# Small input transfers merged, count rows aligned, four turned tiles spread over three PSUM banks, and row products moved from VectorE to GpSimd and ScalarE

**Trace summary.** The page is one execution under the profiler, slowest core; times in us unless marked ns, Lnnn a source line. Parts: engine busy times, 40 slices in busy tenths (PEclk is TensorE's granted clock), DMA queues, the critical chain, the costliest instruction groups (busy, mean ns, idle before and its releaser), DMA issues.

```text
span 224.0 us, 3321 instructions
## 1 busy us (share of the span) xinstructions
PE 216.5 (97%) x1140; PEld 172.0 (77%) x1140; DVE 167.0 (75%) x273; ACT 84.5 (38%) x160; POOL 97.9 (44%) x126
## 2 busy tenths in 40 slices
PE   8899799999999999999999999999999999999995
PEld 6456578677877788887888888888888888888884
DVE  6788999699999934877999999997764852262223
ACT  3289998554436230143136232341243211340000
POOL 8533665605344539991218366553654215000000
PEclk9999999999999999999999999999999999999999
DMA  5899500534300011344453525323206000002222
GB/s 147 303 394 396 223 1 0 97 94 136 70 31 1 3 44 51 97 133 148 106 178 94 148 65 166 92 96 100 89 3 187 0 0 0 3 3 93 94 94 94
DMA packets 15938, 22.81 MB, mean 102 GB/s; under 512 B 2224, under 2 KB 9392, under 8 KB 15792
## 3 DMA queue, kind: packets, MB, share of 16 engines
q1 hardware_dynamic: 15056, 22.18, 31.3%
q10 hardware_dynamic: 864, 0.40, 0.7%
HBM read 15.23 MB, written 7.34 MB: 101 GB/s over the span
## 4 chain that ended last, share of the span: by engine, by line
PE 79%; DVE 10%; DMA 7%; ACT 1%; issue 1%; SPq 1%; POOLq 0%; DVEq 0%
PE bank L901 16%; PE bank L903 16%; PE bank L902 16%; PE bank L1063 13%; PE bank L912 11%; DMA xs<-in_x 4%; PE bank L923 3%; DVE ohL L629 2%; PE bank L979 2%; DMA u_sb<-u_dram 2%; DVE g_scr L667 2%; DVE ohW L633 1%; DVE uh L676 1%; DMA u_dram<-u_col 1%; DVE hT_lo L698 1%
## 5 line engine op out<-in xcount | busy, mean ns | idle before, releaser
L440 POOL TENSOR_TENSOR A<-A,stage 128x296 f16 x33 | 26.2, 793 | 29.3 <-ACT stage L539 25.7
L1063 PE MATMUL bank<-A,h_lo 128*128 128x512 f32 x64 | 25.3, 396 | 0.0
L1063 PE MATMUL bank<-A,h_hi 128*128 128x512 f32 x64 | 25.2, 394 | 0.0
L901 PE MATMUL bank<-V_hi,pT_hi 128*128 128x512 f32 x64 | 25.0, 391 | 0.0
L902 PE MATMUL bank<-V_lo,pT_hi 128*128 128x512 f32 x64 | 24.9, 390 | 0.0
L903 PE MATMUL bank<-V_hi,pT_lo 128*128 128x512 f32 x64 | 24.9, 389 | 0.0
L901 PE MATMUL bank<-hT_hi,GT_hi 128*128 128x512 f32 x64 | 24.9, 389 | 0.0
L902 PE MATMUL bank<-hT_lo,GT_hi 128*128 128x512 f32 x64 | 24.9, 389 | 0.0
L903 PE MATMUL bank<-hT_hi,GT_lo 128*128 128x512 f32 x64 | 24.9, 389 | 0.0
L629 DVE TENSOR_TENSOR ohL<-bank,lo_b 128x1024 bf16<-128x1024 bf16 x33 | 22.5, 681 | 0.9 <-PE bank L923 0.8
L497 ACT ACTIVATE h2f<-xs,nmr,rstd 128x512 f32<-128x512 f32 x8 | 6.5, 816 | 36.6 <-POOL nmr L419 36.6
(11 more groups left out here) (138 smaller groups left out, 499.8 us busy)
## 6 DMA issues: line engine op xcount, KB each, us to landing
turned_dram<-turned SPq DMA_DIRECT2D x32, 128.0 KB, 2.3
pT_f<-turned_dram SPq DMA_DIRECT2D x8, 512.0 KB, 3.3
xs<-in_x SPq DMA_DIRECT2D x4, 512.0 KB, 9.1
out_dram<-o_sb SPq DMA_DIRECT2D x7, 256.0 KB, 2.0
wv_raw<-in_wv SPq DMA_DIRECT2D x1, 1024.0 KB, 12.3
wk_rows<-in_wk SPq DMA_DIRECT2D x1, 1024.0 KB, 13.2
wq_rows<-in_wq SPq DMA_DIRECT2D x1, 1024.0 KB, 12.3
rows_dram<-rows_tn SPq DMA_DIRECT2D x16, 64.0 KB, 1.9
```

The lines of the kernel that those rows point to most:

```text
L440: nc.gpsimd.tensor_tensor(part, f(part), stage[q % STAGES][:, :, :], ALU.add).then_inc(added, 1)
L901: mm(out, lhs[0][a], rhs[0][b], start=(first and k == 0), stop=False)
L1063: last = mm(bank[AGG_BANK[n]][:, :], h2[hl][:, h, m * P:(m + 1) * P], A[:, h, half * HALF:(half + 1) * HALF], start=(h == 0 and hl == 0), ...
```

**Starting point.**

- median of three runs: 225.2 us (224.81, 225.2, 226.13)
- the profiled execution's own time: 225.79 us
- its span in the profile: 224.0 us
- TensorE busy in the span: 216.5 us (97%)
- VectorE, ScalarE, GpSimd busy: 167.0, 84.5, 97.9 us
- TensorE clock granted: 1.00 in every stretch

**Task.**

```python
edge_index = stack([src, dst])
h = maximum(layernorm(x), 0)
q, k, v = h @ Wq + bq, h @ Wk + bk, h @ Wv + bv
adj = zeros((N, N)).at[src, dst].set(1.0)
a = q @ k.T / sqrt(512)
a = a * adj + (1 - adj) * NEG              # NEG = -1e6
x = x + softmax(a) @ v
h = maximum(layernorm(x), 0)
agg = segment_sum(h[src], dst, N) / maximum(degree(dst), 1)
x = x + (h + alpha * (agg @ W.T + b))
```

**Patch.** The transfers of `mid`, `src` and `dst` become one, issued by ScalarE, and those of `bq`, `bk` and `alpha` become another. The rows of A begin at a multiple of 64 bytes. The turned tiles T0 to T3 go to banks 6, 2, 6 and 3 in place of bank 6 alone. The product of each row tile with u is an elementwise multiplication by GpSimd and a sum by ScalarE, in place of one operation of VectorE. The lists of steps of all engines are new, and small tiles have other places.

```diff
-PAD = 20
+PAD = 24
...
-PE_ORDER = ("Mk0 Mk1 bb c3 M0 c2 M1 T0 c1 M2 c1 T1 c1 M3 c1 T2 c1 T3 c2 G0 G1 c1 G2 G3 c1 V0 c1 V1 c2 V2 c2 V3 c1 V4 V5 c2 "
-            "V6 c2 G4 c3 G5 c2 G6 c2 V7 c2 G7")
-ACT_ORDER = ("sum0 sum1 sq0 k0 k1 sq1 k2 sum2 sum3 k3 M0 rows0 k4 rows1 T0 sq2 sq3 k5 M1 T1 k6 rows2 k7 M2 k8 T2 rows3 M3 k9 "
-             "T3 sum4 sum5 wv0 sq4 k10 sq5 wv1 sum6 sum7 sq6 rows4 sq7 rows5 G0 k11 k12 G1 rows6 G2 k13 k14 rows7 T4 G3 V0 "
-             "V1 k15 k16 V2 k17 k18 k19 T5 V3 T6 V4 k20 k21 T7 k22 k23 V5 k24 V6 G4 k25 k26 G5 k27 k28 G6 k29 k30 V7 k31 G7 "
-             "k32")
-DVE_ORDER = ("o3 bb o4 M0 o2 T0 o1 M1 T1 o2 T2 M2 M3 o1 T3 gsum o1 usum wv0 turn4 wv1 G0 o1 G1 dot0 o2 turn5 G2 o1 dot1 o1 "
-             "turn6 G3 T4 V0 dot2 o1 V1 turn7 dot3 V2 T5 o1 dot4 o1 T6 V3 o2 T7 dot5 V4 o3 dot6 V5 o2 V6 o3 dot7 G4 o1 G5 G6 "
-             "V7 G7")
-POOL_ORDER = ("mean0 add0 norm0 add1 mean1 add2 norm1 add3 add4 add5 add6 add7 mean2 add8 add9 norm2 mean3 norm3 add10 add11 "
-              "add12 add13 add14 add15 add16 add17 add18 add19 add20 add21 add22 add23 add24 add25 add26 add27 add28 add29 "
-              "add30 add31 add32")
+PE_ORDER = ("Mk0 Mk1 c2 M0 c2 M1 bb M2 c2 T0 T1 M3 c2 T2 c1 T3 G0 c1 G1 c2 G2 c1 G3 c2 V0 c2 V1 c1 V2 c2 V3 c2 V4 c2 V5 c2 "
+            "V6 c1 G4 c2 G5 c2 G6 c1 V7 c1 G7")
+ACT_ORDER = ("sum0 sum1 sum2 sum3 k0 k1 sq0 sq1 k2 sq2 k3 M0 sq3 rows0 rows1 k4 M1 T0 T1 M2 rows2 k5 M3 rows3 T2 k6 sum4 "
+             "sum5 T3 k7 sum6 sq4 sum7 sq5 wv0 k8 k9 rows4 wv1 k10 G0 k11 k12 k13 rows5 G1 G2 k14 G3 sq6 k15 sq7 V0 k16 dot0 "
+             "dot1 rows6 k17 k18 dot2 k19 V1 T4 rows7 k20 T5 k21 V2 k22 V3 dot3 T6 k23 V4 k24 dot4 k25 T7 k26 V5 dot5 dot6 "
+             "dot7 k27 k28 V6 k29 k30 G4 G5 G6 k31 V7 k32 G7")
+DVE_ORDER = ("o7 bb M0 o2 M1 T0 T1 M2 o1 M3 o1 T2 T3 usum o1 gsum o1 wv0 o3 G0 wv1 o1 turn4 G1 G2 o1 turn5 o1 G3 turn6 o2 V0 "
+             "o2 turn7 T4 o1 V1 T5 o1 V2 o1 T6 V3 o2 T7 V4 V5 o3 negc0 V6 o2 G4 G5 G6 V7 G7")
+POOL_ORDER = ("mean0 add0 mean1 norm0 add1 add2 norm1 add3 add4 add5 mean2 add6 add7 norm2 add8 add9 add10 add11 mean3 add12 "
+              "add13 mul0 add14 mul1 norm3 add15 mul2 add16 add17 add18 add19 mul3 mul4 add20 add21 mul5 add22 add23 mul6 "
+              "add24 add25 mul7 add26 add27 add28 add29 add30 add31 add32")
 TURNED = 4
+T_BANK = (6, 2, 6, 3)
...
+        at[0] += (-(at[0] + PAD * 4)) % 64
         r_A = region(NT * PITCH * 4)
...
-        r_e = region(4 * ET * 4)
-        src_i, dst_i = (place(n, [P, ET], I32, r_e + 4 * ET * i) for i, n in enumerate(("src_i", "dst_i")))
-        lo_b, key_b = (place(n, [P, ET, 2], BF16, r_e + 4 * ET * (2 + i)) for i, n in enumerate(("lo_b", "key_b")))
+        r_e = region(4 * ET * 4 + 4 * (NB + 7))
+        edges_i = place("edges_i", [P, 2 * ET + NB], I32, r_e)
+        src_i, dst_i, mid_i = edges_i[:, 0:ET], edges_i[:, ET:2 * ET], edges_i[:, 2 * ET:]
+        lo_b, key_b = (place(n, [P, ET, 2], BF16, r_e + 4 * ET * (2 + i) + 4 * (NB + 7)) for i, n in enumerate(("lo_b", "key_b")))
         dsum = place("dsum", [P, N], F32R, r_e)
...
+        vecs = small("vecs", [P, 2 * KD + 1], F32)
+        bqk = vecs[:, 0:2 * KD].rearrange("p (a k) -> p a k", a=2)
+        alpha = vecs[:, 2 * KD:2 * KD + 1]
...
-                    sp.dma_start(mid_i[:, :], mid_d.partition_broadcast(P)).then_inc(ld_mid, 16)
-                    sp.dma_start(src_i[:, :], src_d).then_inc(ld_edges, 16)
...
+            def row_product(n):
+
+                pool.wait_ge(relu, n + 1)
+                pool.wait_ge(u_back, 16)
+                if n >= 2:
+                    pool.wait_ge(dots, n - 1)
+                nc.gpsimd.tensor_tensor(uh[n % 2][:, :], h1[:, n, :], u_sb[:, :], ALU.mult).then_inc(products, 1)
...
+                elif step == "mul":
+                    row_product(n)
...
-            act.dma_start(dst_i[:, :], dst_d).then_inc(ld_edges, 16)
-            act.dma_start(bqk[:, 0, :], bq_d).then_inc(ld_bqk, 16)
-            act.dma_start(bqk[:, 1, :], bk_d).then_inc(ld_bqk, 16)
-            act.dma_start(alpha[:, :], alpha_d.partition_broadcast(P)).then_inc(ld_b, 16)
+            act.dma_start(edges_i[:, :], edges_d).then_inc(ld_edges, 16)
+            act.dma_start(vecs[:, :], vecs_d).then_inc(ld_bqk, 16)
...
+                elif step == "dot":
+                    act.wait_ge(products, n + 1)
+                    nc.scalar.activation(uh[n % 2][:, :], uh[n % 2][:, :], ACT.Copy, accum_out=c_f[:, n:n + 1]).then_inc(dots, 1)
...
-                        act.wait_ge(dots, n + 1)
+                        act.wait_ge(products, n + 1)
                         nc.scalar.activation(V[0][:, n, :], ps[:, :], ACT.Copy).then_inc(proj_hi, 1)
...
-                dve.wait_ge(ld_mid, 16)
-                link(nc.vector.tensor_tensor(win0[:, :, :], rel_i[:, :, :], bcast(mid_i[:, :], 2, BATCH), ALU.add))
...
-                elif step == "dot":
-
-                    dve.wait_ge(relu, n + 1)
-                    dve.wait_ge(u_back, 16)
-                    if n >= 2:
-                        dve.wait_ge(dots, n - 1)
-                    nc.vector.tensor_tensor_reduce(
-                        out=uh[n % 2][:, :], in0=h1[:, n, :], in1=u_sb[:, :], scale=1.0, scalar=0.0, op0=ALU.mult, op1=ALU.add,
-                        accum_out=c_f[:, n:n + 1]).then_inc(dots, 1)
-                    if n == NT - 1:
-                        dve.wait_ge(dots, NT)
-                        dve.wait_ge(bb_kept, 1)
-                        link(nc.vector.tensor_scalar(negc[:, :], c_f[:, :], bb[:, :], None, ALU.add))
-                        nc.vector.tensor_scalar(negc[:, :], negc[:, :], -1.0, NEG, ALU.mult, ALU.add).then_inc(c_ready, 1)
+                elif step == "negc":
+                    dve.wait_ge(dots, NT)
+                    dve.wait_ge(bb_kept, 1)
+                    link(nc.vector.tensor_scalar(negc[:, :], c_f[:, :], bb[:, :], None, ALU.add))
+                    nc.vector.tensor_scalar(negc[:, :], negc[:, :], -1.0, NEG, ALU.mult, ALU.add).then_inc(c_ready, 1)
...
-                    if n >= 1:
-                        pe.wait_ge(hT_lo, n)
+                    if n == 2:
+                        pe.wait_ge(hT_lo, 1)
+                    if n % 2:
+                        pe.wait_ge(proj_lo, n // 2 + 1)
                     for k in range(KD):
-                        last = nc.tensor.transpose(bank[6][:, k * P:(k + 1) * P], h1[:, n, k * P:(k + 1) * P],
+                        last = nc.tensor.transpose(bank[T_BANK[n]][:, k * P:(k + 1) * P], h1[:, n, k * P:(k + 1) * P],
                                                    ident[:, :])
                     last.then_inc(hT_ps, 1)
                 elif step == "Mk":
...
+                    if i in (4, 5):
+                        pe.wait_ge(hT_lo, 2 * (i - 3))
```

More of the change, by code:

```diff
@@ L70, in window @@
     return STEP * u
[L73 removed]
+assert PITCH % 16 == 0 and LEFT <= PAD and SPAN - LEFT <= PAD and NT * SPAN <= 512
 assert P * (SPAN // APART + 1) * (WIN // STEP + 1) < EXACT
[L86 to L97 removed]
+PE_ORDER = ("Mk0 Mk1 c2 M0 c2 M1 bb M2 c2 T0 T1 M3 c2 T2 c1 T3 G0 c1 G1 c2 G2 c1 G3 c2 V0 c2 V1 c1 V2 c2 V3 c2 V4 c2 V5 c2 "
+            "V6 c1 G4 c2 G5 c2 G6 c1 V7 c1 G7")
+ACT_ORDER = ("sum0 sum1 sum2 sum3 k0 k1 sq0 sq1 k2 sq2 k3 M0 sq3 rows0 rows1 k4 M1 T0 T1 M2 rows2 k5 M3 rows3 T2 k6 sum4 "
[3 rows of a table added]
+DVE_ORDER = ("o7 bb M0 o2 M1 T0 T1 M2 o1 M3 o1 T2 T3 usum o1 gsum o1 wv0 o3 G0 wv1 o1 turn4 G1 G2 o1 turn5 o1 G3 turn6 o2 V0 "
[3 more added lines that the diff above has]
+              "add24 add25 mul7 add26 add27 add28 add29 add30 add31 add32")
 TURNED = 4
+T_BANK = (6, 2, 6, 3)
 WARM = 6
@@ L119, with gnn_kernel @@
 NPROJ = len(PROJ)
-def gnn_kernel(nc, x_d, src_d, dst_d, mid_d, wqT_d, wkT_d, wk_d, wq_d, bqrow_d, bkrow_d, u_d, turned_d, rows_d, wv_d, wT_d, bq_d, bk_d, bv_d, b_d, alpha_d, out_d):
+def gnn_kernel(nc, x_d, edges_d, wqT_d, wkT_d, wk_d, wq_d, bqrow_d, bkrow_d, u_d, turned_d, rows_d, wv_d, wT_d, vecs_d, bv_d, b_d, out_d):
     with ExitStack() as ctx:
@@ L208, in gnn_kernel @@
                  for i in range(STAGES)]
-        mid_i, col_i = (place(n, [P, NB], I32, r_W1 + 15 * KB + 512 + 256 * i) for i, n in enumerate(("mid_i", "col_i")))
+        col_i = place("col_i", [P, NB], I32, r_W1 + 15 * KB + 512)
         past_w = place("past_w", [P, 1], F32, r_W1 + 15 * KB + 992)
@@ L223, in gnn_kernel @@
         wt_raw = place("wt_raw", [P, KD, D], F32, r_W1 + 8 * KB)
-        r_e = region(4 * ET * 4)
-        src_i, dst_i = (place(n, [P, ET], I32, r_e + 4 * ET * i) for i, n in enumerate(("src_i", "dst_i")))
-        lo_b, key_b = (place(n, [P, ET, 2], BF16, r_e + 4 * ET * (2 + i)) for i, n in enumerate(("lo_b", "key_b")))
+        r_e = region(4 * ET * 4 + 4 * (NB + 7))
+        edges_i = place("edges_i", [P, 2 * ET + NB], I32, r_e)
+        src_i, dst_i, mid_i = edges_i[:, 0:ET], edges_i[:, ET:2 * ET], edges_i[:, 2 * ET:]
```

(76 more changed lines are left out.)

**Effect.** The changed kernel takes 227.24 us (median of 4 runs, 227.08 to 227.42), the kernel before, timed beside it, 225.38 us. The ratio is 1.01, with a 95% interval of 1.0065 to 1.0136: about 1.9 us slower, where 2.6 us faster was forecast. The profiled span is 225.5 us, against 224.0 us.

What follows compares the result with a forecast made beforehand. TensorE was taken to set the end, with only its 3.7 us of waits before 70 us open to change. Terms of -1.3 - 0.8 - 0.3 - 0.2 = -2.6 us gave 222.6 us, between 221.0 and 224.7.

Steps and rivals of the forecast that it cites:

- the scores and everything behind them are not changed: TensorE from 70 us on, busy without a gap: no change, so only its 3.7 us of earlier waits can be won or lost.
- if the new order of the steps brings no waits of its own: Condition on the sum of -2.6 us, for TensorE's work ahead of the scores: the reordered steps add no waits.
- The turned tiles on three banks: Turns on banks 6, 2, 6, 3 take away most of one turn's 1.4 us wait on shared bank 6: -1.3 us.
- the 1.4 us wait for the low part: TensorE's wait in one turn for the low part of the turned tile before, as all four turns share bank 6.
- The relief of VectorE: VectorE, full from 50 to 60 us, loses eight products with u, 5.4 us, and 1.7 us of waiting: -0.8 us.
- waits for the low parts of G: TensorE's three waits, 1.0 us in all, for parts VectorE brings late; most should go with the products with u.
- The merged transfers: Two transfers fewer ahead of the later weight slices and x in SyncE's queue: -0.3 us of a 0.7 us wait.
- The 0.7 us wait for a slice: TensorE's wait for a weight slice before 70 us, of which 0.3 us was to go.
- The slower side: GpSimd waits for u, count additions queue; staging, counting and V's banks hold TensorE 1 us more than won: 226.2 us; slower 0.08.

**Why the prediction was wrong.**

**The main cause is where the tiles lie, and the prediction did not look there.** It said that the scores and everything behind them are not changed, so that only TensorE's idle time before 70 us counts: it put the pace of all later matmuls at no change, without a reason. The steps were not changed, but the addresses of their tiles were. Padding and aligning the matrix A of edge counts moved the tiles behind it by 288 bytes against the turned tiles hT and the products G and V ahead of it. The three-pass matmuls of attention and output, with one operand on each side, then started about 233 ns after the one before, not 226.7 ns. In the attention this is 192 x 6.4 ns = 1.2 us, and the output product grew by 0.5 us; the aggregation gave 0.2 us back. In G and V it is 16 x 0.05 us = 0.8 us, but waits hid most of it: once the distance was mended, as in the second run below, the scores of the changed kernel started only 0.2 us earlier. Two runs show it from both sides. One added line that moves the tiles behind A by 32 bytes made the kernel before take 227.37 us, against 225.07 us. The changed kernel with its 32 bytes put ahead of hT instead of ahead of A, so that only hT, G and V moved, took 225.69 us with 226.7 ns, against 227.24 us; the distance is then 256 bytes more than in the kernel before. Its ratio to the kernel before is then 1.0026 (0.9982 to 1.0069) and not 1.01 (1.0065 to 1.0136), and its profiled span 223.9 us and not 225.5 us, 1.5 us of the difference from the scores on.

What matters is the distance between the two operands. With all tiles moved by 32 bytes the kernel before took 224.93 us at 226.7 ns. Attention matmuls ran at 226.7 ns with the distance as before or 256 bytes more, and at about 233 ns with 32, 288, 320 and 384 bytes more. The distance before is itself a multiple of 256: from V to the first tile of pT it is 32,768 bytes of V, 34,048 of A, 16,384 of xs and 8,192 of the probabilities, 91,392 = 357 x 256. In the aggregation of the changed kernel the matmuls of the third row tile of A, whose distance had become a multiple of 256, fell from 233 to 227 ns. So these runs fit a rule of 256 bytes for attention and output, though not for all: the seventh row tile, also at a multiple, averaged 230.5 ns, and output matmuls of half width were faster off the multiple (116.7 ns, against 120.0 ns). Nothing shows why; a clash between the reads of the next weights and of the moving tile would look like this, but that was not tested. The page "TensorE: Matmul & The Clock Gate" of the Trainium skill, section "Step-by-step: what each phase is for", says that the moving operand and the weight load have independent read ports, so that loading the next weights takes no read bandwidth from the running matmul. A pace that depends on the distance between the two tiles does not fit full independence, and the measurement decides.

**The sum held only "if the new order of the steps brings no waits of its own", and this failed, for about as much as the distance cost.** With the distance mended in this way, the new orders and the moved products were still there, and the time was 225.69 us (1.0026 of the kernel before). With the merged transfers and the three banks but the old orders and the old products it was 223.89 us (0.9976). That is 1.8 us by the medians and 1.1 us by the ratios. The traces show where: from the end of the first products of the weights (about 11.5 us in both) to the first score TensorE took 69.9 us, not 67.7 us. Of these 2.2 us 1.3 us are longer waits of TensorE for ScalarE and VectorE (4.0 us, not 2.7 us); the rest is not traced. Which of the new orders, or whether the products on GpSimd, does that was not separated. Against the forecast of 222.6 us both costs count; against the kernel before, the gains from the transfers hid much of this one.

**The turned tiles on three banks, counted as 1.3 us, gave about 0.2 us.** The mechanism was seen rightly: the 1.4 us wait for the low part went away. But with that alone added to the merged transfers the kernel took 223.89 us (ratio 0.9976), against 224.21 us (0.9961) without: the medians and the ratios point different ways, and neither allows 1.3 us. In the traces the stretch up to the first score shrank from 67.9 to 67.7 us. The turn then waited 1.1 us for the rows of h from ScalarE. From 20 to 30 us VectorE and ScalarE are both nearly full (9.5 and 9.9 us), and the wait for one of them hid a wait for the other. In the changed kernel, with its new orders, ScalarE is busy for all of these 10 us and TensorE for 7.7 us of them, where it had 8.7 us with the old orders and three banks.

**The relief of VectorE, counted as 0.8 us, brought no gain that the traces show.** Leaving the eight products with u out altogether, with merged transfers and three banks, took the kernel from 223.89 to 223.67 us (ratio 0.9976 to 0.9955, within the intervals) and left the stretch up to the first score at 67.7 us. The prediction blamed them for waits for the low parts of G, 1.0 us in its profile. The same steps with all tiles moved by 32 bytes showed 0.4 us of them, and with the merged transfers and the banks 0.5 us stood both with and without the products. In the chain of waits of the changed kernel VectorE runs without a gap from 19.3 to 42.8 us but for a few hundredths, on one-hot tiles, low parts and the sums for u and g; the products began only at 41.7 us. Leaving the products out took VectorE from 10.0 to 8.3 us of work between 50 and 60 us, but TensorE was busy for all of these 10 us in both kernels.

**The merged transfers, counted as 0.3 us, were the one real gain, and that term was too small.** Alone they gave 0.9 us (224.21 against 225.07 us, ratio 0.9961, 0.9939 to 0.9983). In the traces it lies ahead of the end of the first products of the weights: the later weight slices took 7.9 us to land, not 8.4 us, and x 8.3 us, not 9.1 us. The 0.7 us wait for a slice is no measure of it: it was missing as well with the old transfers and all tiles moved by 32 bytes, and 0.5 us of it stood in a run with the merged ones.

**The slower side was named for the wrong reason.** GpSimd was to stall on u and hold back the counting. In the trace after, its products waited 2.4 us in all, for ScalarE's sums, and TensorE waited for none of the sums. TensorE's 1.4 us of waiting for copies of counts fell at 22.8 and 24.8 us, before the first product of GpSimd at 41.7 us. That the kernel came out slower all the same owes nothing to this way.

**What to carry to other kernels.**

A change that makes a tile longer or aligns it moves all tiles behind it; where matmuls take one operand from each side, compare the start-to-start time of untouched matmuls before and after, and keep the distance between the operands where it was (here, a multiple of 256 bytes was free, and 32 or 128 bytes beyond such a multiple cost 3% of each full-width matmul; 64 bytes beyond cost the attention and G as much, whose stationary operand lies behind A, but output and V, whose moving operand does, 1% or less). Read all stages of the trace for this, also those whose code the diff does not touch. And where two engines are full in one stretch, a wait taken away from one comes back as a wait for the other: size it by removing the work, not by the length of the wait.

**What the runs showed of the hardware beyond that.**

**GpSimd and VectorE stretch each other's work where both read the on-chip memory.** The subtraction that makes the low part of a turned tile from two tiles in SBUF, the on-chip memory, took 682 ns each before and 1046 ns after in the mean; the one that reads a PSUM bank for V did not change (683 and 681 ns). Groups of VectorE, 40 to 82 us, kernel after:

```profile
L733 DVE TENSOR_TENSOR V_lo<-bank,V_hi 128x512 fp32r<-128x512 f32 x8 | 5.4, 681 | 2.3 <-ACT V_hi L570 2.3
...
L706 DVE TENSOR_TENSOR hT_lo<-hT_f,hT_hi 128x512 fp32r<-128x512 f32 x4 | 4.2, 1046 | 0.0
```

The mean hides two kinds. Two of the four took 0.68 us as before. One took 1.62 us beside a product and then a count addition of GpSimd, and one 1.21 us beside a count addition. VectorE's rows, then GpSimd's:

```profile
55.67 1.62 DVE L706 TENSOR_TENSOR hT_lo<-hT_f,hT_hi 128x512 fp32r<-128x512 f32 x1
58.77 0.68 DVE L706 TENSOR_TENSOR hT_lo<-hT_f,hT_hi 128x512 fp32r<-128x512 f32 x1
61.90 1.21 DVE L706 TENSOR_TENSOR hT_lo<-hT_f,hT_hi 128x512 fp32r<-128x512 f32 x1
...
54.19 2.55 POOL L451 TENSOR_TENSOR uh<-h,u_sb 128x512 f32<-128x512 f32 x2
56.69 1.19 POOL L443 TENSOR_TENSOR A<-A,stage 128x296 f16 x1
...
61.83 0.73 POOL L443 TENSOR_TENSOR A<-A,stage 128x296 f16 x1
```

So it is not the products alone. Both slow subtractions ended 0.55 us after the GpSimd instruction that they had met (at 56.74 and 62.56 us), which fits a wait for its end and not slower work. In the kernel before such a pair met as well, and there GpSimd paid: the subtraction kept its 0.68 us, and the addition took 1.28 us instead of 0.73 us:

```profile
51.45 0.68 DVE L693 TENSOR_TENSOR hT_lo<-hT_f,hT_hi 128x512 fp32r<-128x512 f32 x1
...
51.43 1.28 POOL L440 TENSOR_TENSOR A<-A,stage 128x296 f16 x1 [0.23 <-POOL A L440]
```

The page "GPSIMD Engine Reference" of the Trainium skill, section "Key points", says that GpSimd shares its SBUF interfaces with VectorE, with contention where VectorE's instruction has two inputs in SBUF. The rows above agree: both tiles of the stretched subtraction lie in SBUF, and the one that kept its time reads a PSUM bank.

**A fall of the granted clock went with a longer time in the kernel before, not in the changed one.** In the profile of the changed kernel with the tiles behind A on multiples of 64 bytes the granted clock fell to 0.50, the lower level of 1.2 GHz, after TensorE had been busy for 0.92 and 1.11 us of two stretches of 2 us:

```profile
24.00:26.00 2.00, 0.92 (x14) 0.73 (x12) 2.00 (x5) 2.00 (x6) 0.05 (x1) 1.00 0.07 27
26.00:28.00 2.00, 1.11 (x6) 0.79 (x4) 2.00 (x5) 2.00 (x7) 0.96 (x2) 0.91 0.05 12
28.00:30.00 2.00, 2.00 (x6) 1.51 (x6) 1.93 (x5) 2.00 (x7) 1.02 (x3) 0.50 0.02 4
30.00:32.00 2.00, 2.00 (x15) 1.46 (x14) 1.97 (x6) 1.05 (x2) 1.76 (x3) 0.74 0.00 0
```

The first G product took from 27.12 to 31.55 us there, 4.4 us in place of 2.9 us, and yet the scores started at 81.74 us, as in the profile of the changed kernel itself, where the clock stayed at 1.00: what the clock took, TensorE did not have to wait later. The clock did not fall each time: in the changed kernel with the tiles ahead of A moved by 32 bytes TensorE was also busy for 0.92 and 1.11 us of these two stretches, and the clock stayed at 1.00. The timed runs agree on the price. Two runs of the changed kernel with a mean granted clock of 0.992 took 227.08 and 227.12 us, two with 1.00 took 227.35 and 227.42 us. Every run of the kernel before with 0.992 took 227.06 us or more, against about 225 us in its medians.

**The aligned rows of A shorten one thing that nobody waits for.** The sums of degrees over A took 2005 ns each after the change, 2126 ns before, and no run that kept the old row length came under 2.11 us for one of them; the count additions on GpSimd did not change (794 and 795 ns).
